# Experts' first layer as three float32r products with the rows as stationary operand, and the list of tokens computed in fewer serial steps

## What was changed

Each slot's turned rows and each slot's first-layer weights are split in two float32r parts, high (rounded) and low (the rest). TensorE holds the rows and passes 512 weight columns by, in three products for each of four depth groups: high-high, high-low, low-high. The result has the tokens on partitions, so VectorE copies it out of PSUM and TensorE turns it with four transposes before Gelu. ScalarE makes the high parts and VectorE the low parts (for slot 0, GpSimd makes two of them); the copies of the weights as they were go. TensorE's program does the second layer of slot s-1 behind the first layer of slot s. The list of tokens is computed from counts taken one step earlier, in interleaved chains, with bfloat16 tables of which ScalarE prepares one ahead; GpSimd's product there goes. Three gathers of normed rows, not two, stand first in GpSimd's program, and from then on they are issued one slot further ahead; expert 2's load waits for the first of them to land. The filling products ahead of the list are 6, not 9.

```diff
@@ -94,7 +94,7 @@
-BEFORE = {"XOUT": 3, "TURN1": 1, "QKV": 3, "SELF": 3, "AV": 1, "OUT": 3, "GATE": 1, "RANK": 2, "SLOTS": 9, "FIRST": 9}
+BEFORE = {"XOUT": 3, "TURN1": 1, "QKV": 3, "SELF": 3, "AV": 1, "OUT": 3, "GATE": 1, "RANK": 2, "SLOTS": 6, "FIRST": 9}
...
+                if t == T - 1:
+                    until.wait_ge(in_row_made, 1)
+                    act.activation(row_in_row[:, 0:T - 1, :], in_row[:, 0:T - 1, :], ACT.Copy, scale=const("row")).then_inc(own_rows_made, 1)
...
-            b = own.done(dve.tensor_scalar(rank_tile_i[:, ts], rank_i[:, ts], 7, None, ALU.arith_shift_right))
-            until.wait_ge(dve_own, a)
-            a = own.done(dve.tensor_copy(slot_row[:, ts], rank_row_i[:, ts]))
-            until.wait_ge(dve_own, b)
-            own.done(dve.tensor_copy(slot_tile[:, ts], rank_tile_i[:, ts]))
+            own.done(dve.tensor_scalar(rank_tile_i[:, ts], rank_i[:, ts], 7, None, ALU.arith_shift_right))
             until.wait_ge(dve_own, a)
             n = ts.stop - ts.start
             dve.tensor_tensor(in_row[:, ts, :], const("iota").unsqueeze(1).broadcast_to([P, n, P]),
-                              slot_row[:, ts].unsqueeze(2).broadcast_to([P, n, P]), ALU.is_equal).then_inc(in_row_made, 1)
+                              rank_row_i[:, ts].unsqueeze(2).broadcast_to([P, n, P]), ALU.is_equal).then_inc(in_row_made, 1)
         def stages(step):
...
-            if t >= 0:
+            if 0 <= t < T - 1:
...
-                    place_ranks(slice(0, T - 1) if t == T - 2 else slice(T - 1, T))
+                    place_ranks(slice(0, T - 1))
         until.wait_ge(x_loaded[0], 16)
...
         sp.dma_start(w_all[0][:, E - 1 - e, 0, :, :], ins["L0_ffn_W1"][e].rearrange("(k p) n -> p k n", p=P)).then_inc(expert_loaded[e], 16)
-        sp.dma_start(w_all[0][:, E - 1 - e, 1, :, :], ins["L0_ffn_W2"][e].rearrange("(k p) n -> p k n", p=P)).then_inc(expert_loaded[e], 16)
+        sp.dma_start(w_all[0][:, E - 1 - e, 1, :, :], ins["L0_ffn_W2"][e].rearrange("(k p) n -> p k n", p=P)).then_inc(second_loaded if e == EARLY else expert_loaded[e], 16)
+    def last_ranks():
+        dve, until, own = nc.vector, Until(nc.vector), dve_results
+        bank = banks[bank_of["rank"]]
+        until.wait_ge(rank_done, T)
+        until.wait_ge(dve_own, own.count)
+        total = own.done(dve.tensor_tensor(starts[:, :], bank[:, E:2 * E], running[:, :], ALU.add))
+        placed = own.done(dve.tensor_tensor(logits[:, :], bank[:, 0:E], running[:, :], ALU.add))
+        until.wait_ge(dve_own, total)
+        padded = own.done(dve.tensor_scalar(count_i[:, :], starts[:, :], 1.0, float(P - 1), ALU.max, ALU.add))
+        until.wait_ge(dve_own, placed)
+        own_place = own.done(dve.tensor_tensor(logits[:, :], logits[:, :], onehot[:, T - 1, :], ALU.mult))
+        until.wait_ge(dve_own, padded)
+        counted = own.done(dve.tensor_scalar(count_i[:, :], count_i[:, :], 7, None, ALU.arith_shift_right))
+        until.wait_ge(dve_own, own_place)
+        ranked = own.done(dve.tensor_reduce(rank[:, T - 1:T], logits[:, :], AX.X, ALU.add))
+        until.wait_ge(dve_own, counted)
+        ended = own.done(dve.tensor_tensor_scan(ends[:, :], const("ones"), count_i[:, :], 0.0, ALU.mult, ALU.add))
+        until.wait_ge(dve_own, ranked)
+        whole = own.done(dve.tensor_copy(rank_i[:, T - 1:T], rank[:, T - 1:T]))
+        until.wait_ge(dve_own, ended)
+        own.done(dve.tensor_tensor(starts[:, :], ends[:, :], count_i[:, :], ALU.subtract))
+        until.wait_ge(dve_own, whole)
+        row = own.done(dve.tensor_scalar(rank_row_i[:, T - 1:T], rank_i[:, T - 1:T], P - 1, None, ALU.bitwise_and))
+        own.done(dve.tensor_scalar(rank_tile_i[:, T - 1:T], rank_i[:, T - 1:T], 7, None, ALU.arith_shift_right))
+        until.wait_ge(dve_own, row)
+        dve.tensor_tensor(in_row[:, T - 1, :], const("iota"), rank_row_i[:, T - 1:T].broadcast_to([P, P]), ALU.is_equal).then_inc(in_row_made, 1)
+        until.wait_ge(in_row_made, 2)
+        dve.tensor_scalar(row_in_row[:, T - 1, :], in_row[:, T - 1, :], const("row"), None, ALU.mult).then_inc(last_own_rows_made, 1)
+        until.wait_ge(dve_own, own.count)
     tensor_program()
     scalar_program()
...
     LEAD = NR - 2
     rows = [sb(f"rows{i}", [P, D]) for i in range(NR)]
+    rows_hi, rows_lo = ([sb(f"{n}{i}", [P, G, P], F32R) for i in range(2)] for n in ("rows_hi", "rows_lo"))
+    first = [sb(f"first{i}", [P, FI]) for i in range(2)]
     hidden = [sb(f"hidden{i}", [P, G, P]) for i in range(2)]
     routing = ExitStack()
...
-    def loaded_to(until, s):
+    def loaded_to(until, s, layers):
         for e in range(min(s, E - 1) + 1):
-            until.wait_ge(expert_loaded[e], 32)
+            until.wait_ge(expert_loaded[e], 16 if e == EARLY else 32)
+        if layers == 2 and s >= EARLY:
+            until.wait_ge(second_loaded, 16)
     def expert_sync_program():
...
+        until.wait_ge(normed_gathered[0], 16)
         load_expert(sp, EARLY)
         until.wait_ge(rows_gathered[0], 16)
...
-        until.wait_ge(ids_made, 2)
+        until.wait_ge(in_tile_made, 1)
+        until.wait_ge(own_rows_made, 1)
+        for t in range(T):
+            if t == T - 1:
+                until.wait_ge(last_own_rows_made, 1)
+            done = pe.matmul(banks[1][:, 0:SW], row_in_row[:, t, :], in_tile[:, t, :], start=(t == 0), stop=(t == T - 1))
+        done.then_inc(rows_summed, 1)
+        until.wait_ge(ids_made, 1)
         for t in range(T):
             until.wait_ge(in_row_made, t // (T - 1) + 1)
-            done = pe.matmul(banks[0][:, 0:2 * SW], in_row[:, t, :], tile_and_row[:, t, :, :].rearrange("p a s -> p (a s)"),
-                             start=(t == 0), stop=(t == T - 1))
+            done = pe.matmul(banks[0][:, 0:SW], in_row[:, t, :], tile_in_tile[:, t, :], start=(t == 0), stop=(t == T - 1))
         done.then_inc(slots_summed, 1)
         def turn_rows(s):
             bank = (scores[:, 2, :], att_bank)[s % 2]
             until.wait_ge(normed_gathered[s % NN], 16 * (s // NN + 1))
-            until.wait_ge(x_moved_e, s - 1)
+            until.wait_ge(rows_cut, s - 1)
+            until.wait_ge(rows_low, s - 1)
             for g in range(G):
                 done = pe.transpose(bank[:, g * P:(g + 1) * P], normed3[s % NN][:, g * P:(g + 1) * P], ident)
             done.then_inc(turned_e, 1)
-        fill(BEFORE["FIRST"])
-        turn_rows(0)
-        for s in range(SLOTS):
-            h = s % 2
-            until.wait_ge(x_moved_e, s + 1)
-            until.wait_ge(w1_copied, 2 * (s + 1))
-            until.wait_ge(w1_copied_dve, 3 * (s + 1))
+        def first_layer(s):
+            bank, hi, lo = scores[:, s % 2, :], rows_hi[s % 2], rows_lo[s % 2]
+            until.wait_ge(rows_cut, s + 1)
+            until.wait_ge(rows_low, s + 1)
+            until.wait_ge(first_moved, s - 1)
+            for k in range(G):
+                until.wait_ge(w1_cut, G * s + k + 1)
+                if s == 0 and k < 2:
+                    until.wait_ge(w1_low_first, k + 1)
+                else:
+                    until.wait_ge(w1_low, G * s + k - 1)
+                pe.matmul(bank, hi[:, k, :], w1_hi[:, k, :], start=(k == 0), stop=False)
+                pe.matmul(bank, hi[:, k, :], w1_lo[:, k, :], start=False, stop=False)
+                pe.matmul(bank, lo[:, k, :], w1_hi[:, k, :], start=False, stop=(k == G - 1)).then_inc(first_done, 1)
+        def turn_first(s):
+            bank = (scores[:, 3, :], banks[2])[s % 2]
+            until.wait_ge(first_moved, s + 1)
+            until.wait_ge(gelu_done, G * (s - 1))
-                if m % 2 == 0:
-                    until.wait_ge(gelu_done, G * (s - 1) + m + 2)
-                for k in range(G):
-                    done = pe.matmul(scores[:, m // 2, (m % 2) * P:(m % 2 + 1) * P],
-                                     w1[h * G + k][:, m * P:(m + 1) * P], rows_t[h][:, k, :], start=(k == 0), stop=(k == G - 1))
-                if m % 2:
-                    done.then_inc(first_done, 1)
-            if s + 1 < SLOTS:
-                turn_rows(s + 1)
+                done = pe.transpose(bank[:, m * P:(m + 1) * P], first[s % 2][:, m * P:(m + 1) * P], ident)
+            done.then_inc(first_turned, 1)
+        def second_layer(s):
             bank = banks[s % 2]
             until.wait_ge(summed, s - 1)
             if s == 0:
                 until.wait_ge(known, PUT_AT)
-            loaded_to(until, s)
+            loaded_to(until, s, 2)
             until.wait_ge(known, EXPERTS)
             place = pe.value_load(at_i[0:1, s:s + 1], min_val=0, max_val=E - 1)
             for m in range(G):
                 until.wait_ge(gelu_done, G * s + m + 1)
-                done = pe.matmul(bank[:, :], hidden[h][:, m, :], w_of[:, bass.ds(place, 1), 1, m, :].rearrange("p a n -> p (a n)"),
+                done = pe.matmul(bank[:, :], hidden[s % 2][:, m, :], w_of[:, bass.ds(place, 1), 1, m, :].rearrange("p a n -> p (a n)"),
```

(163 more changed lines are left out.)

12 lines of the change are left out of this document (3 added, 9 removed).

## The computation

```python
def _L0_ffn_ref(x, Wg, bg, W1, b1, W2, b2):      # x 64x32x512, 8 experts, W1 and W2 8x512x512
    xf = x.reshape(-1, Hd)                        # 2048 tokens
    gates = jax.nn.softmax(xf @ Wg + bg, axis=-1)
    idx = jnp.argmax(gates, axis=-1)
    h = jax.nn.gelu(jnp.einsum('th,ehi->tei', xf, W1) + b1, approximate=False)
    y = jnp.einsum('tei,eih->teh', h, W2) + b2
    out = jnp.take_along_axis(y, idx[:, None, None], axis=1)[:, 0, :]
    return out.reshape(B, S, Hd)
...
x = x + _L0_ffn_ref(_layernorm(x, axis=-1), ...)
```

## Baseline

| | |
|---|---|
| time, median of 3 (lowest to highest) | 861.88 us (861.32 to 863.35) |
| profiled execution: time, span | 861.99 us, 859.9 us |
| mean granted TensorE clock | 0.99 of full speed |
| busy share of the span: PE, DVE, ACT, POOL | 90%, 61%, 46%, 36% |
| first slot's transposes begin; last scatter issued | 677.0 us; 857.75 us |
| window 720 to 840 us: PE, DVE, ACT, POOL busy | 100%, 23%, 39%, 60% |
| window 700 to 720 us: DMA busy share, granted clock | 1.04, 0.91 |
| VectorE, one 128x512 float32 sum (L1592) | 688 ns |
| ScalarE, one 128x512 copy (L1516), one Gelu of 128x128 (L1535) | 621 ns, 364 ns |

### Its profile

The page is one execution under the profiler, slowest core; times in us unless marked ns, Lnnn a source line. Parts: engine busy times, 40 slices in busy tenths (PEclk is TensorE's granted clock), DMA queues, the critical chain, the costliest instruction groups (busy, mean ns, idle before and its releaser), DMA issues.

```text
span 859.9 us, 27044 instructions
## 1 busy us (share of the span) xinstructions
PE 772.8 (90%) x11024; PEld 595.0 (69%) x11024; DVE 521.0 (61%) x1126; ACT 397.3 (46%) x1015; POOL 307.5 (36%) x637
## 2 busy tenths in 40 slices
PE   4798879989899898988989899898998989999998
PEld 3445767768676786867768677686776757777775
DVE  3378687777877768787777877778646311222231
ACT  2244464564645556464554645646321323333332
POOL 2012523324234242333233333243220436865541
PEclk9899999999999999999999999999999999999999
DMA  9945565555546565474554635454051798644420
GB/s 257 328 118 121 137 146 122 136 141 138 147 114 161 123 162 137 100 186 123 147 142 110 176 115 136 144 136 101 28 193 51 231 390 304 193 151 135 138 89 1
DMA packets 113850, 129.19 MB, mean 150 GB/s; under 512 B 13950, under 2 KB 80766, under 8 KB 113728
## 3 DMA queue, kind: packets, MB, share of 16 engines
q1 hardware_dynamic: 105984, 109.35, 46.5%
q0 software_dynamic: 5520, 16.26, 5.6%
q10 hardware_dynamic: 2224, 1.86, 0.7%
HBM read 114.85 MB, written 14.42 MB: 150 GB/s over the span
## 4 chain that ended last, share of the span: by engine, by line
PE 60%; DVE 16%; POOL 7%; issue 7%; ACT 4%; DMA 3%; SPq 3%; DVEq 0%; POOLq 0%
PE bank L493 10%; PE bank L1500 9%; PE scores L1485 8%; PE bank L495 8%; PE bank L494 8%; PE bank L487 4%; PE scores L544 3%; PE scores L534 3%; PE bank L558 2%; DVE negmax L1021 2%; DMA keys<-in_ctx 2%; POOL soft L1309 2%; PE bank L598 2%; POOL operand_lo L1286 2%; ACT norm_w L787 2%
## 5 line engine op out<-in xcount | busy, mean ns | idle before, releaser
L819 ACT ACTIVATE prob<-scores,negmax 128x257 f32<-128x257 f32 x256 | 118.2, 477 | 42.7 <-DVE negmax L1021 42.0
L493 PE MATMUL bank<-qkv_hi,operand_hi 128*128 128x396 f32 x256 | 98.9, 386 | 4.3 <-DVE operand_lo L1025 4.2
L1592 DVE TENSOR_TENSOR rows<-rows,bank 128x512 f32<-128x512 f32 x23 | 15.8, 688 | 139.9 <-PE bank L1500 124.2
L1011 DVE STREAM_TRANSPOSE k_t<-keys 128x512 f32<-128x512 f32 x128 | 88.2, 690 | 12.0 <-DMA keys<-in_ctx 12.0
L1021 DVE TENSOR_REDUCE negmax<-scores 128x2 f32<-128x514 f32 x128 | 82.1, 683 | 21.7 <-PE scores L534 21.7
L1485 PEld LDWEIGHTS scores<-rows_t,w 128*128 128x128 f32 x736 | 85.7, 192 | 11.4 <-issue 10.5
L494 PE MATMUL bank<-qkv_lo,operand_hi 128*128 128x396 f32 x256 | 88.1, 344 | 0.0
L495 PE MATMUL bank<-qkv_hi,operand_lo 128*128 128x396 f32 x256 | 87.8, 343 | 0.0
L1485 PE MATMUL scores<-rows_t,w 128*128 128x128 f32 x736 | 86.0, 275 | 0.7 <-ACT rows_t L1523 0.7
L1500 PE MATMUL bank<-w_all,hidden 128*128 x184 | 84.7, 604 | 0.4 <-issue 0.2
L544 PE MATMUL scores<-consts,prob 128*128 128x128 f32 x512 | 77.6, 276 | 1.6 <-ACT prob L819 1.6
(11 more groups left out here) (228 smaller groups left out, 1550.6 us busy)
## 6 DMA issues: line engine op xcount, KB each, us to landing
keys<-in_ctx SPq DMA_DIRECT2D x256, 128.0 KB, 4.3
context<-in_ctx SPq DMA_DIRECT2D x64, 512.0 KB, 4.1
w_all<-in_L_ffn_W SPq DMA_DIRECT2D x16, 1024.0 KB, 12.8
b<-in_L_ffn_b SPq DMA_DIRECT2D x23, 256.0 KB, 4.2
norm_scratch<-norm SPq DMA_DIRECT2D x16, 256.0 KB, 2.0
x_tile<-in_x SPq DMA_DIRECT2D x8, 256.0 KB, 5.3
x_pair<-in_x SPq DMA_DIRECT2D x8, 256.0 KB, 4.8
x_scratch<-x_tile SPq DMA_DIRECT2D x8, 256.0 KB, 2.5
```

Of the source, the lines that this page charges most:

```text
L493: pe.matmul(to, op_hi[op][:, c, :], w_hi[name][:, c, columns], start=(c == 0), stop=False)
L819: act.activation(prob[pair][:, gg, :], scores[:, g, 0:J], ACT.Exp, bias=negmax[b % 2][:, g:g + 1], accum_out=sums[t % 2][:, g, bl:bl + 1]) ...
L1011: dve.transpose(dst, src).then_inc(keys_turned, 1)
```

## Forecast, written ahead of the run

TensorE was taken to set the experts' pace from slot 3 on, with the start bound otherwise. 6.5 + 3 + 2.3 - 1 made about 11 us off, so 851 us; no range, but about 864 us in the slower case.

## On the chip

The kernel needs nearly the same time, 0.46% less.

| | before | after |
|---|---|---|
| time, median of 20 runs each, side by side (lowest to highest) | 865.57 us (861.32 to 869.24) | 860.88 us (856.09 to 866.32) |
| ratio, 95% interval | | 0.9954 (0.9936 to 0.9972) |
| profiled execution: time, span | 861.99 us, 859.9 us | 856.09 us, 854.2 us |
| last tile's ranking product starts | 665.83 us | 665.12 us |
| first slot's transposes start | 677.00 us | 676.22 us |

The account below looks back on a forecast made before the run.

Parts of the forecast that it names:

- The slot had been forecast at 7.12 us: Experts' slots on TensorE: twelve products 2.80 us, four more transposes 0.44; 0.33 us less a slot, 6.5 us over about 20.
- the start, where 5 us and more were booked: First slots: about 3 us from rows fetched ahead, 1.3 from the shorter token list, 1 from the first gather.
- one more slot of rows fetched ahead wins back about 3 us of the 7 lost at the start: Before slot 3: GpSimd waits 6.0 us for a bias, TensorE 3.7 for the gather; fetching further ahead regains about 3.
- The list of tokens, forecast 1.3 us shorter: Ahead of the experts: the shorter token list gives about 1.3 us.
- The quicker first gather, forecast at 1 us: Start of the experts: the first gather, without a weight load beside it, gives about 1 us.
- The drain, forecast at 1 us: Kernel's end: the last slot's transposes and the first Gelu lie open, costing about 1 us.
- The way to slower, a ring over VectorE: Single split-weight buffer: if VectorE's loop takes 7.8 us a slot, not 5, slots lose 7 us, about 864; no chance given.

## Review

### Why the forecast had the direction and missed the size

The main cause of the measured gain is the shorter slot. The first layer's sixteen float32 products took 3.57 us; twelve float32r products of 512 columns, 0.23 us apart, take 2.77 us, and four more transposes 0.44. A slot takes 7.08 us instead of 7.45. From slot 5's first product to slot 22's that is 119.78 us instead of 126.54: seventeen slots of 0.37 us, 6.3 us, and 0.44 us because the last of these stretches holds no rows' transposes, which were done one slot ahead. The slot had been forecast at 7.12 us and its worth at 6.5 us; this step was right. In the longer series the kernel before took 865.57 us, not the 861.88 that the forecast of 851 us started from, so 3.7 us of the distance to the measured 860.88 us come from the starting value; the rest is the start, where 5 us and more were booked and nothing came.

The account of the two traces, by TensorE's marks: last ranking product 0.71 us earlier (the unchanged part ran that much ahead, at least in part by chance); from there to the first transposes 0.07 us less; from the first transposes to slot 5's first product 2.03 us less, but with slot 4's second layer of 3.43 us still to do and 0.44 us of transposes already done, so 0.96 us more; slots 5 to 22 6.32 us less; behind slot 22's first product 3.96 us more, 3.43 of which is that postponed second layer and 0.53 the drain. The sum is 0.71 + 0.07 - 0.96 + 6.32 - 0.53 = 5.61 us, as TensorE's ends say (856.24 and 850.63 us).

**The step that failed first: "one more slot of rows fetched ahead wins back about 3 us of the 7 lost at the start".** Nothing was won, for three reasons that the runs show.

The new TensorE order turns a slot's rows ahead of the first layer before it, so it asks for each slot's rows one first layer sooner, and the additional gather is used up. With the transposes put behind that first layer, slot 5 came 2.4 us sooner.

GpSimd's program still has each later gather behind bias sums, and a sum waits for a bias that lands behind 2 MB of an expert's weights; the change moved each of these gathers forward by one sum only. With the gathers two sums further forward the changed kernel took 0.9899 of the time of the kernel before, and slot 5 came 5.3 us sooner, 3.2 of it the two waits for rows and 1.6 the clock of slots 0 and 1. Moving them forward by two sums in the kernel before gave 0.9937, and its slot 3 came 6.8 us sooner. So the old start lost its 7 us to gathers that stood behind bias sums. The forecast had seen this in the rows (a wait of 6.0 us for a bias, then one of 3.7 us for a gather) and credited the number of gathers ahead; these two runs change place and number together and don't say what the number alone is worth.

The change also made the biases late. The wait for the first gather puts expert 2's load right beside the gather of slot 0's residual rows, and SyncE issues the first bias only once these have landed: 19.9 us after the last ranking product instead of 15.1, so the first bias sum began at 24.9 us instead of 20.2. With expert 2 loaded at once the sum began at 22.7 us, and slot 5 came 1.8 us sooner.

**The same stretch was also given new waits, which the forecast left out.** The first slot's rows must be split twice in sequence, and its result copied, with nothing else for TensorE to do: it waits 1.46 us (0.69 before, for one copy) and 2.01 us. The five shorter slots of the start, about 1.8 us, vanish in this. In the profiled execution slot 0's products stood 0.43 us apart, at the lower level of the clock; in two other kernels, with the same two waits, they stood 0.23 us apart and the clock fell later, so how much it costs differs between executions. With filling products in the two waits the clock was full, and the kernel took 0.9971 of the time before: the low clock costs the first two slots, and the next gather sets when slot 3 begins all the same.

**The list of tokens, forecast 1.3 us shorter, came out even.** GpSimd makes two low parts of weights in 2.50 us beside it, and VectorE is held: two steps took 1.11 and 1.58 us that take 0.17 and 0.56 us with GpSimd idle. With that work on VectorE behind the list, the first transposes came 1.4 us sooner, as forecast, and the end didn't move (0.9943 against 0.9954): TensorE waited 2.98 us instead of 2.12 for slot 4's rows, and slot 5 came no sooner.

**The quicker first gather, forecast at 1 us, didn't come.** From its issue to the transposes it took 3.71 us, and 3.70 before with a weight load beside it. With the load put back to its old place the gather was as quick (3.75 us), and the kernel took 0.9930. The wait buys nothing here; it costs the start 1.8 us, and what it costs at the end lies within the intervals.

**The drain, forecast at 1 us, was right**: behind the postponed second layer the last slot's transposes and first Gelu lie open for 1.16 us (845.76 to 846.92 us). The last slot's shorter first layer gives 0.73 us back, so that the end, without the postponed second layer, takes 7.71 us from slot 22's first product instead of 7.18: 0.53 us more.

The way to slower, a ring over VectorE that takes longer than TensorE's work, did not happen as the change stands: VectorE's seven passes, some held by GpSimd, fit in 7.08 us. It is near, though. With the rows' transposes moved by one place it set slots of 7.45 to 7.47 us from slot 11 on.

What stays open: what one more gather ahead is worth by itself, with the old TensorE order, was not run. Nor were the early load and the early gathers tried together. With the early gathers ScalarE waits 2.4 to 4.3 us for the weights of five slots, so bytes are the next limit there, and how much of the start they hold is not measured.

### What to carry to other kernels

When an in-order queue holds both the prefetches and a consumer of slow data, count where each prefetch stands behind that consumer, before counting how many there are; here one slot more of depth was worth nothing, since the reordered consumer asked for it sooner. When a load is held back to keep a gather clear, look for what it lands beside instead. A gain in a stage that waits for transfers should be booked at zero until the wait that ends last there is named; here a chain 1.4 us shorter and a full clock both disappeared in it. When work moves to an idle engine, look at whether another engine stands still beside it: here two small steps of VectorE grew from 0.73 us to 2.69 us next to GpSimd.

### What the runs showed of the hardware

- A 128x512 float32r product is issued every 0.23 us at the full clock and every 0.43 us at the lower level; the float32 second layer of the same columns takes 3.43 us for four, 0.86 each.
- VectorE stood still for most or all of a GpSimd instruction. A step of 0.17 us took 1.11 us beside a product of 1.25 us. Late in the kernel, four low-weight passes took 2.48 us without a GpSimd sum beside them and 3.82 us with one (1.27 us) inside. A copy of 128x4, 0.17 us by itself, took 1.41 us beside a sum of 1.28 us.
- The lower clock does not come at a fixed place: behind the same wait of 1.46 us, slot 0's float32r products stood 0.43 us apart in one execution and 0.23 us in another.
- The unchanged attention part ended anywhere from 665.1 to 672.7 us in the eight profiled executions. The mean granted clock of an execution goes with its time: of the changed kernel's runs, those at 0.976 took 864.7 to 866.3 us and the one at 0.988 took 856.1 us. A difference of 4 us needs many runs side by side, or marks within the trace.
